# Eight-head attention in a graph network: weighted rows scaled in two operations a group instead of four

## What was changed

A scaling now covers eight steps (`GROUP`) instead of four. The first half is scaled at the end of the group before; the scaling ahead of the first add is gone; the second half is scaled behind the fourth add; nothing is scaled behind the eighth. TensorE waits for a scaling at steps 0 and 8 alone. ScalarE, which writes the next group's weights into the same PSUM tile, waits for two scalings a group instead of four.

```diff
                         if reused:
-                            act.wait_ge(*ph.at("scaled", 4 * g))
+                            act.wait_ge(*ph.at("scaled", 2 * g))
                         nc.scalar.activation(weights_ps, z_all[:, 0:n], ACT.Exp).then_inc(ph("ex"), 1)
...
                             if k % GROUP == 0:
                                 pe.wait_ge(*ph.at("act_onehot", 2 * g + k // GROUP + 1))
-                            if k % 4 == 0:
-                                pe.wait_ge(*ph.at("scaled", 4 * g + k // 4 + 1))
+                                pe.wait_ge(*ph.at("scaled", 2 * g + k // GROUP + 1))
...
                 def scale(b, q):
 
-                    rh = G_b[b][:, 4 * q:4 * q + 4, 0:D].rearrange("p k (h c) -> p k h c", h=heads)
-                    ex = weights_ps.rearrange("p (h k) -> p k h", h=heads)[:, 4 * q:4 * q + 4, :]
-                    nc.vector.tensor_tensor(rh, rh, ex.unsqueeze(3).broadcast_to([P, 4, heads, D // heads]),
+                    half = slice(GROUP * q, GROUP * q + GROUP)
+                    rh = G_b[b][:, half, 0:D].rearrange("p k (h c) -> p k h c", h=heads)
+                    ex = weights_ps.rearrange("p (h k) -> p k h", h=heads)[:, half, :]
+                    nc.vector.tensor_tensor(rh, rh, ex.unsqueeze(3).broadcast_to([P, GROUP, heads, D // heads]),
                                             ALU.mult).then_inc(ph("scaled"), 1)
...
                     if after > 1:
                         step_backward(g + 1, True)
-                    if heads > 1:
-                        scale(b, 1)
                     made()
...
-                        if heads > 1 and k in (3, 7):
-                            scale(b, 2 + k // 4)
+                        if heads > 1 and k == 3:
+                            scale(b, 1)
```

## The program it belongs to

```python
h = (x @ W).reshape(n, HEADS, OUT_DIM)                  # 8 heads of 32
e = jax.nn.leaky_relu(a_src[src] + a_dst[dst], 0.2)     # one score per edge and head
m = jax.ops.segment_max(e, dst, num_segments=n)
e = jnp.exp(e - m[dst])
denom = jax.ops.segment_sum(e, dst, num_segments=n)
alpha = e / (denom[dst] + 1e-16)
out = jax.ops.segment_sum(h[src] * alpha[:, :, None], dst, num_segments=n)
```

## The kernel as it stood

| | before |
|---|---|
| time, median of 3 runs | 3221.19 us (3217.64 to 3224.58) |
| time of the profiled execution, and its span | 3222.98 us, 3221.2 us |
| VectorE (DVE) busy | 2190.8 us (68%) |
| TensorE (PE) busy | 2412.0 us (75%) |
| GpSimd (POOL) busy | 2159.4 us (67%) |
| ScalarE (ACT) busy | 1424.2 us (44%) |
| scalings, line 1972, whole program | 104 operations of 128x1024, first at 2640.2 us, last at 3169.9 us |
| adds of 272 columns, line 1740, from 2560 to 3130 us | 377 recorded, 162.1 us, mean 430 ns |

### One profiled run, no edit

How to read it: one execution, slowest core, us unless ns; L and a number is a source line. 1 busy time by engine, 2 the same in 40 slices (tenths; PEclk the granted TensorE clock), 3 DMA queues, 4 the chain that set the end, 5 groups by cost and what they waited for, 6 DMA issues and landing times.

```text
span 3221.2 us, 53736 instructions
## 1 busy us (share of the span) xinstructions
PE 2412.0 (75%) x10312; PEld 1702.2 (53%) x10313; DVE 2190.8 (68%) x6567; ACT 1424.2 (44%) x2912; POOL 2159.4 (67%) x2261
## 2 busy tenths in 40 slices
PE   4799999836556564888888898888888737766775
PEld 3566666524434442566666676666666524444444
DVE  6666666536666667666666645777777638888888
ACT  4222222213333335566666454444444536555552
POOL 4677777457777774777777505777776267777782
PEclk9899999967787876899999999999999968777777
DMA  5555555534444443788888703444445044444451
GB/s 147 184 170 170 169 170 170 129 108 130 129 128 127 126 122 65 248 259 259 266 257 263 178 33 122 130 128 129 129 128 100 27 121 135 136 137 136 136 111 40
DMA packets 241357, 471.46 MB, mean 146 GB/s; under 512 B 51099, under 2 KB 151239, under 8 KB 241212
## 3 DMA queue, kind: packets, MB, share of 16 engines
q0 software_dynamic: 101248, 278.25, 32.6%
q1 hardware_dynamic: 139964, 191.78, 17.8%
HBM read 397.35 MB, written 72.48 MB: 146 GB/s over the span
## 4 chain that ended last, share of the span: by engine, by line
PE 51%; DVE 17%; issue 15%; POOL 6%; DMA 4%; ACT 4%; DVEq 3%; SPq 0%; ACTq 0%; POOLq 0%
PE psum L1217 14%; PE psum L1371 12%; PE psum L1249 10%; DVE acc L1740 5%; PE psum L1510 3%; POOL G L724 3%; PE psum L1238 2%; POOL HT L724 2%; DVE G L2221 2%; DVE G L2157 1%; POOL Q L724 1%; DVE onehot L2137 1%; DVEq L370 1%; DMA HT<-table_gat,srcI 1%; DVEq L1740 1%
## 5 line engine op out<-in xcount | busy, mean ns | idle before, releaser
L1740 DVE TENSOR_TENSOR acc<-acc,psum 128x256 f32 (+2 forms) x2080 | 875.5, 421 | 390.2 <-PE psum L1217 264.9
L1217 PE MATMUL psum<-G,onehot 128*128 128x256 f32 x2496 | 772.4, 405 | 150.4 <-DVE acc L1740 124.9
L1217 PEld LDWEIGHTS psum<-G,onehot 128*128 128x128 f32 x2496 | 428.6, 191 | 383.2 <-DVE acc L1740 287.2
L724 POOL DMA_INDIRECT G<-table_msg,srcI x416 | 395.6, 951 | 172.1 <-issue 90.8
L724 POOL DMA_INDIRECT G<-table_gate,srcI x416 | 408.1, 981 | 146.5 <-issue 89.6
L724 POOL DMA_INDIRECT G<-table_gcn,srcI x416 | 394.4, 948 | 166.0 <-issue 104.2
L1510 PE MATMUL psum<-Q,H 128*128 x832 | 215.7, 406 | 32.8 <-ACT H L1093 32.6
L940 ACT ACTIVATE HT<-HT 128x512 f32<-128x512 f32 x104 | 65.5, 630 | 369.1 <-DVE HT L1749 369.1
L1113 ACT ACTIVATE G<-G 128x1024 f32<-128x1024 f32 x104 | 109.9, 1057 | 268.4 <-DVE G L2221 268.4
L1249 PE MATMUL psum<-w_gate,HT 128*128 128x256 f32 x832 | 218.3, 385 | 0.0
L1371 PE MATMUL psum<-G,onehot 128*128 128x258 f32 (+1 forms) x576 | 214.3, 516 | 4.2 <-DVE G L1972 1.8
(11 more groups left out here) (333 smaller groups left out, 4945.6 us busy)
## 6 DMA issues: line engine op xcount, KB each, us to landing
H<-gate_rows SPq DMA_DIRECT2D x416, 128.0 KB
gate_rows<-HT SPq DMA_DIRECT2D x52, 512.0 KB, 3.4
HT<-dloc_rows SPq DMA_DIRECT2D x52, 512.0 KB, 4.0
gate_rows<-Q SPq DMA_DIRECT2D x46, 512.0 KB, 3.6
H<-dloc_rows SPq DMA_DIRECT2D x26, 512.0 KB, 4.2
HT<-in_edge_attr SPq DMA_DIRECT2D x52, 128.0 KB
G<-table_gcn,srcI POOLq DMA_INDIRECT x416
G<-table_gate,srcI POOLq DMA_INDIRECT x416
```

Of the source, the lines that this page charges most:

```text
L724: pool.indirect_dma_start(out=places[b][:, k, 0:width], out_offset=None, in_=table, in_offset=bass.IndirectOffsetOnAxis(ap=srcI[:, step:st ...
L1217: nc.tensor.matmul(banks[4 + k % 2][:, 0:D], onehot[:, k, :], G[:, k, 0:D], start=True, stop=True).then_inc(ph("mm"), 1)
L1740: nc.vector.tensor_tensor(acc[:, bass.ds(reg, 1), 0:width], acc[:, bass.ds(reg, 1), 0:width], banks[sums_in[k % len(sums_in)]][:, 0:width] ...
```

## On the chip

Change in run time: +0.89%.

The changed kernel took 3251.94 us (median of 6 runs, 3246.44 to 3263.11) against 3224.04 us for the kernel before on the same chips (6 runs): a ratio of 1.0089, 95% interval 1.0074 to 1.0103. It is slower by about 28 us, outside the range that was forecast and on the other side.

The account below looks back on a forecast made before the run. VectorE's fixed order was taken to bound the eight-head stage. A net 0.6 to 0.8 us per group over some 25 groups gave 15 to 20 us, about 15 after GpSimd: 3206 us, range 3196 to 3217.

Parts of the forecast that it names:

- Size of the operation: Eight-head stage, VectorE: one scaling of 2048 elements takes about 2.22 us instead of two times 1.2, saving some 0.15 us a pair.
- The wait behind the first scaling is absorbed: First scaling of a group grows by 1.03 us, VectorE's 0.73 us wait for TensorE absorbs part; next operation about 0.3 us later.
- VectorE works almost without a gap and sets the pace: Eight-head stage: VectorE's fixed order of operations sets the pace, read from one group with a pitch of 20.40 us.
- The adds start about 0.8 us earlier: Start of a group: the 1.1 us scaling ahead of the first add goes, so the adds start about 0.8 us earlier.
- TensorE has its scatters ready by then: Behind the eighth add: the 1.1 us scaling goes and VectorE need not wait for TensorE's scatters there.
- The way to slower: First scatter waits for the doubled scaling, TensorE starts 0.5 us later at lower clock; 0.3 us a group, 3229 us; slower 0.06.
- GpSimd as a floor: Eight-head groups: a gather costs about 1.27 us, 20.3 us for 16, so a pitch far below 20 cannot be kept.

## Looking back

### Why the prediction was wrong

The forecast was 3206 us, 15 us less than the 3221 us known then; the change cost 28 us (3251.94 against 3224.04 us). The main cause: TensorE runs at half clock for parts of every group, the scalings that were taken away had covered slow scatters, and VectorE now waits for these scatters. Its wait for scatters ahead of the adds rose from 40.4 to 80.7 us over the eight-head groups. With matmuls of no use put into TensorE's idle time, that wait was 39.4 us and the change cost nothing: 3222.86 us, against 3225.21 for the kernel before with the same matmuls. With two gathers of sixteen left out of both as well, the change gained 16.1 us (3196.01 against 3212.14 us).

- **Size of the operation: right.** 2.22 us was estimated for 2048 elements, 2.26 measured. The Trainium skill, "VectorE: DVE Perf Modes", section "The TRN2 errata", says that each instruction on SBUF data pays a fixed latency, so that fewer and larger ones pay it less often. The trace agrees, and shows how little it is: two operations of 1.20 us against one of 2.26, 0.14 us for a pair.
- **The wait behind the first scaling is absorbed: right.** It was 0.73 us in the group read and is gone; the first add starts 0.63 us earlier on the mean (0.8 forecast).
- **VectorE works almost without a gap and sets the pace: the premise, and only partly so.** In the group read VectorE stood idle for 3.1 of 20.4 us. That group was also not the pattern of all: the mean pitch was 20.82 us, and its first two scatters took 1.26 us where 16 of the 25 groups had 2.0 or more.
- **"The adds start about 0.8 us earlier", carried on to the rest of the group: the step that failed first.** From the first to the fourth add VectorE took 3.10 us instead of 2.12, since two scatters take 2.18 us at a granted clock of 0.50 and 1.18 us at 1.00. The slow stretch was in the trace of before as well (0.50 from 2808.0 to 2817.1 us in the group read), but VectorE was still busy with the second scaling when it began. The sum put the wait for these scatters at nothing. With the first two scalings alone merged, the kernel took 0.22% longer.
- **"TensorE has its scatters ready by then": the step that failed second.** The doubled scaling behind the fourth add stands in front of the row that TensorE's transposes wait for, so its extra 1.07 us lie on the chain. Taking out the scaling behind the eighth add was to give back 1.1 us; it gave 0.36, and VectorE now waits 0.50 us a group for the scatter that used to get ready behind it. Between the two kernels with matmuls of no use in TensorE's idle time the same step gave back 0.76 us, so the clock is a part of it; that the rest is the order of the operations is argued and not shown. With the last two scalings alone merged, the kernel took 0.67% longer.
- **The way to slower was named, its size was not.** It had the doubled first scaling delay TensorE into a lower clock, at 0.3 us a group and 3229 us. The first two scatters were slow in 16 of 25 groups without that delay; with it they were in all 25, so the delay is at most a part. The pitch grew by 1.01 us, not by 0.3.
- **GpSimd as a floor: named, and priced too low.** The prediction put 16 gathers at 20.3 us and yet forecast 19.6 to 19.8 us for a group of 20.4; by its own figure some 0.1 us a group was to be had. At the measured pitch of 21.83 us the gathers, 20.0 us for 16, bound nothing. Once TensorE was kept busy they held the changed kernel at 20.17 us a group, and the change gained nothing until two of the sixteen were left out.

With matmuls of no use in TensorE's idle time the first two scatters of the changed kernel ran at a granted clock of 1.00 in 19 of 25 groups, without them at 0.50 in all. The Trainium skill, "TensorE: Matmul & The Clock Gate", Part 1, says: "the default state is throttled, and activity releases the throttle." The trace agrees in these groups; in the group of before that was read, the clock stayed at 0.50 for 9.1 us though TensorE was busy for 8.2 of them.

What stays open: the merge of the last two scalings was not run alone with TensorE kept busy, so how much of its loss is the clock and how much the order is known only from the stretches. The matmuls of no use were put at four places at once, and which of them matter was not tried. An order with the row for the transposes ahead of the doubled scaling was not tried either.

### What to carry to other kernels

An operation may stand where it covers another engine's slow work. Before it is counted as a gain to remove it, ask what the next wait would be, and cost the other engine's work there at the clock granted in that stretch, not at its best length. Read several groups before one is taken as the pattern. When two small operations become one, look at what the second of them used to run behind and at who waits for the first result behind the merged one: here two merges that saved 0.14 us of work each lengthened a group by a microsecond. And when a floor is lifted, the next may be just below: 20.0 us of gathers lay 0.8 us under a pitch of 20.8.

### What was not expected of the hardware

TensorE held the lower clock while it was busy: in the group of before it was granted 0.50 from 2808.0 to 2817.1 us, at 8.2 of 9.1 us busy. And work of no use paid for itself: eight matmuls of 128 x 256 a group, in the kernel before, made it 0.28% faster.
